# Attention mask added on VectorE together with the row maximum

## What was changed

VectorE adds the mask itself: one `tensor_tensor_reduce` for each of the eight score tiles reads scores from PSUM and the mask from SBUF, writes -(scores + mask) to the tile `P`, and accumulates its minimum, which is the negated row maximum, into `nm`. PE's mask products are dropped and the score products start their own accumulation. The exponentials read `P` in place, with scale -1, and no longer PSUM. PE's wait for a bank to be free is now for the maxima, and no longer for the exponentials; the wait for the transposes of two steps ago moves from ScalarE to VectorE.

```diff
--- before.py
+++ after.py
@@ -557,13 +557,11 @@
                         act.wait_ge(s.pv_ready, u - 2)
                     nc.scalar.activation(PT[:, (u - 1) % 2], bank(5, 2).rearrange("p a (i q) -> p (a i) q", i=4), ACT.Copy).then_inc(s.pt_sb, 1)
                 if u < 32:
-                    if u >= 2:
-                        act.wait_ge(s.p_xp, u - 1)
                     for a in range(2):
                         act.wait_ge(s.max_ready, 2 * u + a + 1)
                         for b in range(4):
                             i = 4 * a + b
-                            ins = nc.scalar.activation(P[:, u % 2, i, :], bank(a)[:, b * 128:(b + 1) * 128], ACT.Exp,
+                            ins = nc.scalar.activation(P[:, u % 2, i, :], P[:, u % 2, i, :], ACT.Exp, scale=-1.0,
                                                        bias=nm[:, u % 2, i:i + 1], accum_out=rs[:, u % 2, i:i + 1])
                         ins.then_inc(s.exp_done, 1)
                 if u + 2 < 32:
@@ -833,11 +831,10 @@
                 for a, keys in enumerate((K01, K10)):
                     pe.wait_ge(s.q_r, 2 * u + a + 1)
                     if u >= 1:
-                        pe.wait_ge(s.exp_done, 2 * u - 1 + a)
-                    mm(bank(a), identb, maskb[:, 4 * g:4 * g + 4, :].rearrange("p b k -> p (b k)"), start=True, stop=False)
+                        pe.wait_ge(s.max_ready, 2 * u - 1 + a)
                     for b in range(4):
                         ins = mm(bank(a)[:, b * 128:(b + 1) * 128], Q[:, u % 2, a, b * 128:(b + 1) * 128], keys[:, 4 * g + b, :],
-                                 start=False, stop=(b == 3))
+                                 start=True, stop=True)
                     ins.then_inc(s.s_ready, 1)
 
             def transpose_probs(u):
@@ -966,7 +963,6 @@
             pe.wait_ge(s.qr_w, 16)
             project(0)
             project(1)
-            pe.wait_ge(s.mask, 4)
             pe.wait_ge(s.kr_sb, 1)
             pe.wait_ge(s.kr_mul, 2)
             for u in range(33):
@@ -1513,10 +1509,16 @@
             rope(1)
             for u in range(33):
                 if u < 32:
+                    if u >= 2:
+                        dve.wait_ge(s.p_xp, u - 1)
                     for a in range(2):
-                        h = slice(4 * a, 4 * a + 4)
                         dve.wait_ge(s.s_ready, 2 * u + a + 1)
-                        red(nm[:, u % 2, h], bank(a).rearrange("p (i k) -> p i k", i=4), AX, ALU.max, negate=True).then_inc(s.max_ready, 1)
+                        for b in range(4):
+                            i = 4 * a + b
+                            ins = nc.vector.tensor_tensor_reduce(P[:, u % 2, i, :], bank(a)[:, b * 128:(b + 1) * 128],
+                                                                 maskb[:, 4 * (u // 8) + b, :], scale=-1.0, scalar=-NEG,
+                                                                 op0=ALU.add, op1=ALU.min, accum_out=nm[:, u % 2, i:i + 1])
+                        ins.then_inc(s.max_ready, 1)
                 if u < 24 and u % 8 < 4:
                     combine(4 * (u // 8 + 1) + u % 8)
                 if u == FFN_SCALE + 1:
```

## The program it belongs to

```python
scores = (einsum('bhqd,bkhd->bhqk', q_nope, k_nope) + einsum('bhqr,bkr->bhqk', q_rope, k_rope)) * scale
good = (k_ids <= qs) & (k_ids >= qs - LOOKBACK)        # b=16, 128 queries, 128 keys, 16 heads
scores = jnp.where(good[:, None, :, :], scores, NEG)   # NEG = -1e30
attn = jax.nn.softmax(scores, axis=-1)
out = einsum('bhqk,bkhd->bqhd', attn, v).reshape(b, lq, H * HD)
return out @ W_o
```

## Baseline

| what | us |
|---|---|
| median of 3 runs (lowest, highest) | 617.39 (616.78, 620.57) |
| the profiled execution: time, span | 615.21, 613.3 |
| PE, DVE, ACT busy over the span | 546.7 (89%), 447.9 (73%), 305.9 (50%) |
| stretch of the attention loop | about 263 to 520 |
| L837, mask products, in the loop | 24.83 busy |
| L839, 512 score products | 68.4 busy |
| L1519, 64 row maxima | 40.9 busy |
| L566, 256 exponentials; their 256 READ_ACCUMULATOR instructions | 89.9; 56.5 busy |
| L1451 and L1453, six ternary instructions of VectorE in the loop | 2.6 + 1.0 + 4.0 + 1.8 busy |
| VectorE idle before L1532, ended by ACT | 29.4 |

### Profiler output for the unedited kernel

How to read it: one execution, slowest core, us unless ns; L and a number is a source line. 1 busy time by engine, 2 the same in 40 slices (tenths; PEclk the granted TensorE clock), 3 DMA queues, 4 the chain that set the end, 5 groups by cost and what they waited for, 6 DMA issues and landing times.

```text
span 613.3 us, 10902 instructions
## 1 busy us (share of the span) xinstructions
PE 546.7 (89%) x3566; PEld 411.2 (67%) x3566; DVE 447.9 (73%) x1061; ACT 305.9 (50%) x907; POOL 265.8 (43%) x352
## 2 busy tenths in 40 slices
PE   1899889777999999577998899999999998899996
PEld 1677767456888875355666687877787877685554
DVE  4799994596584446979868985899668787456764
ACT  2711223401343434356877677776786656425552
POOL 3778872134555514377437733585323432000000
PEclk9999999885999999789999999999999999999999
DMA  7991101905677663011001100014000000000111
GB/s 234 338 310 56 35 27 54 247 0 145 184 209 210 185 119 112 18 34 31 6 2 36 35 1 1 19 35 137 20 1 2 1 1 2 1 1 9 35 35 60
DMA packets 40205, 45.84 MB, mean 75 GB/s; under 512 B 11470, under 2 KB 33304, under 8 KB 40152
## 3 DMA queue, kind: packets, MB, share of 16 engines
q1 hardware_dynamic: 29176, 28.11, 15.7%
q0 software_dynamic: 3792, 10.36, 7.0%
q10 hardware_dynamic: 7184, 6.69, 3.2%
HBM read 32.67 MB, written 12.48 MB: 74 GB/s over the span
## 4 chain that ended last, share of the span: by engine, by line
PE 56%; DVE 25%; ACT 8%; issue 7%; POOL 2%; DMA 2%; DVEq 0%; SPq 0%; ACTq 0%; POOLq 0%
PE PS L765 7%; PE PS L868 5%; PE PS L944 5%; PE PS L637 5%; ACT WE L566 4%; PE PS L839 4%; DVE WE L1413 3%; PE PS L783 3%; PE PS L958 3%; DVE R L1519 2%; DVE X L1398 2%; PE PS L848 2%; PE PS L859 2%; PE PS L656 2%; PE PS L752 2%
## 5 line engine op out<-in xcount | busy, mean ns | idle before, releaser
L566 ACT ACTIVATE WE<-PS,R 128x128 f32<-128x128 f32 x256 | 89.9, 381 | 12.3 <-DVE R L1519 12.2
L1151 POOL TENSOR_TENSOR WE<-WE 64x512 f32<-64x512 f32 x32 | 43.3, 1352 | 118.5 <-issue 93.6
L839 PEld LDWEIGHTS PS<-AR,WE 128*128 128x128 f32 x512 | 68.4, 194 | 3.5 <-issue 1.3
L839 PE MATMUL PS<-AR,WE 128*128 128x128 f32 x512 | 68.4, 277 | 0.0
L637 PE MATMUL PS<-AR 128*128 128x336 f32 (+1 forms) x192 | 51.6, 420 | 17.8 <-DMA AR<-Z 13.3
L558 ACT ACTIVATE WE<-PS 128x1024 f32<-128x1024 f32 x32 | 32.8, 1024 | 61.0 <-PE PS L848 58.2
L1115 POOL DMA_INDIRECT XN<-Xn,tok x47 | 44.7, 951 | 39.8 <-PE PS L752 32.1
L566 ACT ACTIVATION_READ_ACCUMULATOR WE<-PS,R 128x1 f32 x256 | 56.5, 221 | 0.0
L637 PEld LDWEIGHTS PS<-AR 128*128 128x128 f32 x192 | 36.3, 196 | 29.5 <-issue 20.2
L765 PE MATMUL PS<-WE,XN 128*128 x188 | 51.9, 400 | 1.2 <-issue 0.5
L1081 POOL TENSOR_TENSOR AR<-CT 128x224 f32<-128x224 f32 (+6 forms) x105 | 47.3, 487 | 11.6 <-PE PS L637 11.6
(11 more groups left out here) (206 smaller groups left out, 1231.0 us busy)
## 6 DMA issues: line engine op xcount, KB each, us to landing
YG<-XN ACTq DMA_DIRECT2D x47, 128.0 KB, 3.5
X<-in_x SPq DMA_DIRECT2D x4, 512.0 KB, 6.0
AR<-Z SPq DMA_DIRECT2D x4, 512.0 KB, 9.9
WE<-in_Wd SPq DMA_DIRECT2D x1, 2048.0 KB, 13.3
Xn<-XN SPq DMA_DIRECT2D x16, 128.0 KB, 1.7
AR<-in_Wo SPq DMA_DIRECT2D x1, 2048.0 KB, 11.3
Xm<-X SPq DMA_DIRECT2D x32, 64.0 KB
X<-Xm SPq DMA_DIRECT2D x8, 256.0 KB, 3.7
```

Of the source, the lines that this page charges most:

```text
L566: ins = nc.scalar.activation(P[:, u % 2, i, :], bank(a)[:, b * 128:(b + 1) * 128], ACT.Exp, bias=nm[:, u % 2, i:i + 1], accum_out=rs[:, u ...
L839: ins = mm(bank(a)[:, b * 128:(b + 1) * 128], Q[:, u % 2, a, b * 128:(b + 1) * 128], keys[:, 4 * g + b, :], start=False, stop=(b == 3))
L1151: tt(Q[64:128, u % 2, 0, :], ra[64:128, u % 2, :], rbm[64:128, u % 2, :], ALU.add).then_inc(s.q_r, 1)
```

## Expected

PE was taken to bound the steps without a combine and VectorE the twelve with one. Combine steps +19, other steps +2 and late ternary steps about +6 gave +27 on 617.4: 644 us, 80% range 626 to 664.

## Timing with the edit

New time over old: 1.0098, so slower.

The changed kernel takes 625.14 us (median of 4 runs, 622.86 to 627.11); the kernel before took 617.09 us beside it. The ratio is 1.0098, 95% interval 1.0056 to 1.0141: slower by about 1%. The profiled execution took 622.86 us, its span is 620.9 us. The ratios leave out executions in a slower state, which touches one kernel (exponentials from PSUM, three of its twelve executions), and its figures are given both ways.

What follows compares the result with a forecast made beforehand.

Steps and rivals of the forecast that it cites:

- within 1%: Whole kernel: the case of a time within 1% of the kernel before, chance 0.08.
- each of VectorE's eight instructions costs 0.35 us, 2.8 us a step, so +1.6: Attention loop: eight 128x128 VectorE instructions at 0.35 us replace two reductions of 1.17 us, +1.6 us a combine step.
- The prediction's own rival: Eight instructions overlap to about 0.2 us each: combine steps +5, others -9, near 613 us; no separate chance given.
- twelve steps that also run the combine of the block before are 8.59 us long, bound by VectorE, and lose 1.6 us each, 19 us: Combine steps of the attention loop: VectorE is the chain, PE waits; 12 x 1.6 = +19 us.
- exponentials out of SBUF may be slightly shorter: ScalarE's exponentials: slightly shorter reading SBUF, limited by the wait for the second half's maxima; no size given.
- VectorE's own loop is eight maxima, the second half's four exponentials, and 3.3 us: Steps without combine: VectorE's path of maxima, four exponentials, handover and 3.3 us takes 7.7 us against PE's 7.18.
- PE is back to back in the twenty steps without a combine, at 7.62 us: Steps without a gathered residual: PE sets the pace at 7.62 us a step, each mask product adding 0.22 us.
- dropping the mask products frees PE for 0.44 us a step, which is not collected, since VectorE takes over: The 20 other steps: PE's saving of at most 0.44 us is lost to VectorE's loop, 20 x 0.1 = +2 us.
- about 6 us in the six late steps with ternary work on VectorE: Six late steps: ternary instructions (9.4 us), mostly hidden behind PE before, then add about +6 us.

Runs made afterwards that it cites:

- VectorE's part alone: The kernel before with its two row-maximum reductions replaced by the eight masked instructions, PE's mask products kept, exponentials still reading PSUM: 624.06 us against 620.77 us, ratio 1.0048.

## Looking back

### Why the prediction was wrong

The kernel became slower by 1% (625.1 us, ratio 1.0098, interval 1.0056 to 1.0141), where 644 us and a range of 626 to 664 were given. The direction was right, the size, 27 us against 8, was more than three times too large. By its ratio the result lies within 1%, just, to which a chance of 0.08 was given.

**The main cause of the measured outcome** is that the exponentials read SBUF, in place, where they read PSUM before. Eight of them take 3.09 us instead of 2.76 (one every 0.386 us instead of 0.345), and most steps wait for all eight. With the exponentials reading PSUM again, and VectorE doing all of its new work (the mask's values zero, so that the mask is left out), the ratio was 0.9978 (0.9945 to 1.0012) over nine of twelve executions and 1.0002 by the medians of all twelve; the same kernel with exponentials out of SBUF had 1.0098 (1.0063 to 1.0132). That one operand is worth 0.9 to 1.2%, about the whole measured loss. The rest nearly cancels: VectorE's added instructions cost about 0.5%, and PE's dropped products bring about as much.

**Step: each of VectorE's eight instructions costs 0.35 us, 2.8 us a step, so +1.6.** This failed, and it carried the sum. They follow each other every 0.21 us, 1.7 us a step, which is 0.5 us more than the 1.17 of the two reductions. The instruction itself shows 0.28 us, its accumulator read 0.08 us, but the next one starts 0.21 us after the last: pitch counts, not length. The 0.35 us was ScalarE's pitch, taken over to another engine. The prediction's own rival had the right size, about 0.2 us each, and ended near 613 us, 12 us below the measured 625: it lacked the slower exponentials and the path through all eight of them. So mending this term alone would not have given the result.

**Step: twelve steps that also run the combine of the block before are 8.59 us long, bound by VectorE, and lose 1.6 us each, 19 us.** The eleven distances between reciprocals that hold a combine lost 4.3 us in all. With the measured 0.53 us each they would have lost 5.8 us. About 1.15 us of the 4.3 is a half-clock stretch of TensorE (one step took 9.26 us, and 8.11 with the mask products kept), and 0.9 us more lies in a step that ran partly at half clock after the change and not before (9.03 against 8.10 us). Part of VectorE's added time was absorbed: before the change these distances were 8.20 us on average and not 8.59, and the combine's two VectorE instructions became shorter, 24.3 us in total after 27.3.

**Step: exponentials out of SBUF may be slightly shorter.** The reverse, by 0.04 us each. The Trainium skill's page "Perfetto Trace Analysis", section "Optimizing Scalar/DVE Operations", puts ScalarE's data-access overhead per instruction at about 93 ns on SBUF and 51 ns on PSUM. The traces agree: that difference of 42 ns stands beside the measured 41 ns (0.386 against 0.345 us).

**Step: VectorE's own loop is eight maxima, the second half's four exponentials, and 3.3 us.** With the true pitch that path is 1.7 + 4 x 0.386 + 0.2 + 3.3 = 6.7 us, and it doesn't bound. The other path through the same loop, left out of the prediction, does: first half's maxima 0.94, eight exponentials 3.09, a handover of 0.13, then 3.33, which makes the measured 7.49 us. Before it was 7.03.

**Step: PE is back to back in the twenty steps without a combine, at 7.62 us.** This failed for the early ones. Four of them took 7.03 us before the change, bound by that same loop through all eight exponentials: with the mask products dropped and nothing else changed, the four together kept their time (28.09 us, before 28.27). They had no gain to collect and lost 1.7 us together.

**Step: dropping the mask products frees PE for 0.44 us a step, which is not collected, since VectorE takes over.** Half right. The loop does take over at 7.49 us, but that is below the 7.6 to 8.2 us of before, and the steps that PE bounded gained 3.6 us. With the mask products dropped and nothing else changed, the kernel ran at 0.9865 (0.9802 to 0.9928): the products were worth 1.35%, with a wide interval, and 0.8% by the profiled loops. In the changed kernel, putting them back moved the ratio from 1.0098 to 1.0161, so they still bring some 0.6%.

**Step: about 6 us in the six late steps with ternary work on VectorE.** The seven distances that hold it lost 4.4 us: 0.46 us of loop in each makes 3.2 us, and the rest goes with a half-clock stretch that lengthened two of them (9.68 and 9.00 us, where they took 9.02 and 8.45 with the mask products kept; with those kept and no such stretch the loss was 3.2 us). The size was near, but a part of it came from the clock, which the prediction didn't have.

**What the prediction didn't have:** TensorE's clock. After the third of the loop's 32 steps the profile of the changed kernel has three stretches at 1.2 GHz, each after PE had waited (1.88, 2.03 and 1.44 us); the kernel before has none. The first fell in a step that took 9.26 us, and 7.78 before. Of the eight profiles, the three with the mask products kept and the one with only the products dropped have none there; the four that have both VectorE's new work and no mask products have one, one, three and three. So it seems to take both, less work for PE and a longer loop to wait for. This is argued from one profile each, and the gap alone doesn't decide: behind the same 1.88 us the clock stayed at 2.4 GHz with the products kept. The third cost no time (that step took 9.78 us, and 9.77 with the mask products kept), and the others cost roughly 2.4 us of the loop's 6.8, worked out as (9.26 - 8.11) + (64.08 - 62.87), a rough figure. An earlier stretch, in the third step, which took 9.03 us and 8.10 before, appears in every profile but that of the kernel before, also with only the mask products dropped, so that no run shows it to come of the change.

The parts are these: VectorE's part alone +0.5% (measured by itself), the exponentials' operand +1.1% (the changed kernel with products kept, 1.0161, over VectorE's part alone, 1.0048; the two also differ in when PE may write a bank, which showed no gain by itself), the mask products -0.6% (1.0161 to 1.0098). These three end at the measured +1.0% by construction, being steps of one chain. The check from outside is the pair of kernels that differ in the exponentials' operand, with 0.9 to 1.2% against the chain's 1.1%.

### What to carry to other kernels

Take the cost of many small instructions from the pitch between two starts of the same engine, not from their lengths nor from another engine. When a softmax step is a loop between two engines, write down both paths through its halves and re-evaluate both after the change: here the one left out, all exponentials after the first half's maxima, was the one that counted. Moving an operand between PSUM and SBUF is a change of its own: 0.04 us more in each of eight instructions per step (about 1%) outweighed what PE saved (0.6%).

### What the runs showed of the hardware

- ScalarE's 128x128 exponential with an accumulated sum starts every 0.386 us out of SBUF, in place, and every 0.345 us out of PSUM, with the same output tile. The three kernels that read SBUF have the one pace, the five that read PSUM the other.
- VectorE's masked maximum with accumulated output is two instructions in the trace; the pair repeats every 0.21 us when it reads PSUM and SBUF and writes SBUF, every 0.25 us when it writes PSUM, and the accumulator read then shows 0.14 us instead of 0.08. The first consumer starts later too, 1.19 us after the start of four of them instead of 0.94.
- The granted clock fell from 2.4 to 1.2 GHz in the loop of the changed kernel after PE idled (1.88 us in front of the first fall), at the same three steps in two builds of it, and at none of them where PE had its mask products, though the 1.88 us gap was there too. In the kernel before it stayed at 2.4 GHz behind a gap of 3.39 us. What besides the gap decides it is open. The section "HAM oscillation — how this bites in real kernels" of the Trainium skill's page "TensorE: Matmul & The Clock Gate" describes a kernel in which idle gaps, longer waits for DMA there, bring the clock down and the work after the gap runs at the lower one. The trace agrees with the second half: the sixteen products behind the gap took 3.50 us instead of 1.95.
